# Quantised gated block: products ahead of minima, a split last up tile, reordered roundings and ten warming matmuls

## What was changed

All products of up and gate are issued ahead of the minima, which are then taken over four, four and three tiles at a time. The first tile's rounding and product are cut in two. All roundings of gate are issued ahead of those of up. The last half tile of up is computed in two parts of 256 columns, each with its own bank, eviction and column of the statistics. The first three pieces of the rounded product have their high part made right behind their rounding. `keep_warm` issues 10 matmuls instead of 16.

```diff
@@ -48,7 +48,7 @@
 LATE = STEPS - Q_AHEAD
 CAP = QMAX + 0.5 - 2.0 ** -6
 SIG_TOP = 11.090339630053647
-P_FIRST = 8
+LOWEST = ((0, 4), (4, 8), (8, FT))
 OQ_PIECES = [(0, 0, 2), (0, 2, 5), (0, 5, FT)] + [(b, *span) for b in range(1, B) for span in ((0, 5), (5, FT))]
 X2_AT = {60: (0, 1), 61: (2, 3), 62: (4, 5), 63: (6,)}
 EARLY = 4
@@ -531,12 +531,22 @@
                     pe.wait_ge(g_free, 2 * FT + 3)
                 if n >= 8:
                     pe.wait_ge(u_free, n - 7)
+                if n < 2 * FT - 1:
+                    for c in range(HC):
+                        mm = ffn_part(1, n // FT, n % FT, c, UP_BANK(n))
+                    mm.then_inc(u_mm, 1)
+            for half in range(2):
+                pe.wait_ge(u_free, 2 * FT + half - 8)
                 for c in range(HC):
-                    mm = ffn_part(1, n // FT, n % FT, c, UP_BANK(n))
+                    for n, (i, j) in enumerate(((0, 0), (0, 1), (1, 0))):
+                        mm = nc.tensor.matmul(banks[UP_BANK(2 * FT - 1 + half)][:, 0:256],
+                                              wgu[:, 2 * FT - 1, i, c * P:(c + 1) * P],
+                                              xq[:, j, c, 512 + half * 256:768 + half * 256],
+                                              start=c == 0 and n == 0, stop=c == HC - 1 and n == 2)
                 mm.then_inc(u_mm, 1)
-            pe.wait_ge(u_free, 2 * FT)
+            pe.wait_ge(u_free, 2 * FT + 1)
             pe.wait_ge(worst_out, 5)
-            keep_warm(16)
+            keep_warm(10)
 
             pe.wait_ge(wd_loaded, 16 * FT)
             for b in range(B):
@@ -715,13 +725,13 @@
                 rounded(gate_i[:, t, :], gate[:, t, :], QP).then_inc(p_round, 1)
 
             act.wait_ge(q_inv, 3)
-            for t in range(P_FIRST):
+            for t in range(FT):
                 p_rounded(t)
             act.wait_ge(q_inv, 4)
-            for t in range(FT):
+            rounded(up_i[:, 0, 0:512], up[:, 0, 0:512], QU).then_inc(u_round, 1)
+            rounded(up_i[:, 0, 512:TOK], up[:, 0, 512:TOK], QU).then_inc(u_round, 1)
+            for t in range(1, FT):
                 rounded(up_i[:, t, :], up[:, t, :], QU).then_inc(u_round, 1)
-                if t + P_FIRST < FT:
-                    p_rounded(t + P_FIRST)
 
             def oq_half(i):
                 b, first, end = OQ_PIECES[i]
@@ -731,7 +741,9 @@
             act.wait_ge(q_inv, 5)
             for i, (b, first, end) in enumerate(OQ_PIECES):
                 rounded(up_i[:, first:end, b * P:(b + 1) * P], up[:, first:end, b * P:(b + 1) * P], QO).then_inc(oq_round, 1)
-                if i >= 1:
+                if i < 3:
+                    oq_half(i)
+                elif i >= 4:
                     oq_half(i - 1)
             oq_half(len(OQ_PIECES) - 1)
 
@@ -1006,6 +1018,15 @@
                 lo(xq[:, 1, c, cols], x2t_i[:, c, cols], xq[:, 0, c, cols], 0.5).then_inc(xq_lo, 1)
             floor_of(QG, qc[:, QX, 9:10])
 
+            def evacuate_half(half):
+
+                n = 2 * FT - 1
+                part = banks[UP_BANK(n + half)][:, 0:256]
+                dve.wait_ge(u_mm, n + half + 1)
+                nc.vector.tensor_scalar(up[:, FT - 1, 512 + half * 256:768 + half * 256], part, 1.0, None,
+                                        ALU.mult, ALU.max, accum_out=stats[:, QU, 0, n + half:n + half + 1])
+                nc.vector.tensor_reduce(stats[:, QU, 1, n + half:n + half + 1], part, AX.X, ALU.min, negate=True).then_inc(u_free, 1)
+
             def evacuate(dst, q, n, bank, mm_sem, free_sem):
 
                 th, t = n // FT, n % FT
@@ -1057,9 +1078,11 @@
             dve.wait_ge(worst_red, 2)
             quantiser(QP, qc[:, QP, 1:2], -1.0)
             scale_of(QP, qc[:, QG, 10:11])
-            for n in range(FT + 1, 2 * FT):
+            for n in range(FT + 1, 2 * FT - 1):
                 evacuate(up, QU, n, UP_BANK(n), u_mm, u_free)
-            dve.wait_ge(u_free, 2 * FT)
+            evacuate_half(0)
+            evacuate_half(1)
+            dve.wait_ge(u_free, 2 * FT + 1)
             worst_of(QU, 2 * FT)
             dve.wait_ge(worst_red, 3)
             quantiser(QU, qc[:, QG, 1:2])
@@ -1067,19 +1090,20 @@
             chain(nc.vector.tensor_tensor(qc[:, QU, 10:11], qc[:, QU, 3:4], qc[:, QP, 3:4], ALU.mult))
             floor_of(QO, qc[:, QU, 10:11])
 
-            def product(t):
-                dve.wait_ge(u_round, t + 1)
-                dve.wait_ge(p_round, t + 1)
-                nc.vector.tensor_tensor_reduce(up[:, t, :], up_i[:, t, :], gate_i[:, t, :], 1.0, 0.0, ALU.mult, ALU.max,
-                                               stats[:, QO, 0, t:t + 1]).then_inc(o_prod, 1)
-
-            product(0)
-            for t in range(FT):
-                if t + 1 < FT:
-                    product(t + 1)
-                dve.wait_ge(o_prod, t + 1)
-                nc.vector.tensor_reduce(stats[:, QO, 1, t:t + 1], up[:, t, :], AX.X, ALU.min, negate=True).then_inc(o_stat, 1)
-            dve.wait_ge(o_stat, FT)
+            def product(t, first, end, col, rounds):
+                dve.wait_ge(u_round, rounds)
+                return nc.vector.tensor_tensor_reduce(up[:, t, first:end], up_i[:, t, first:end], gate_i[:, t, first:end], 1.0, 0.0,
+                                                      ALU.mult, ALU.max, stats[:, QO, 0, col:col + 1])
+
+            dve.wait_ge(p_round, FT)
+            product(0, 0, 512, FT, 1)
+            product(0, 512, TOK, 0, 2).then_inc(o_prod, 1)
+            for t in range(1, FT):
+                product(t, 0, TOK, t, t + 2).then_inc(o_prod, 1)
+            for k, (first, end) in enumerate(LOWEST):
+                dve.wait_ge(o_prod, end)
+                nc.vector.tensor_reduce(stats[:, QO, 1, k:k + 1], up[:, first:end, :], AX.XY, ALU.min, negate=True).then_inc(o_stat, 1)
+            dve.wait_ge(o_stat, len(LOWEST))
             worst_of(QO, FT)
             dve.wait_ge(worst_red, 4)
             quantiser(QO, qc[:, QO, 1:2])
```

## The computation

```python
def act_qdq(x, bits=16):
    qmax = 2 ** bits - 1
    mn = jnp.minimum(jnp.min(x), 0.0)
    mx = jnp.maximum(jnp.max(x), 0.0)
    scale = jnp.maximum((mx - mn) / qmax, 1e-12)
    zp = jnp.clip(jnp.round(-mn / scale), 0, qmax)
    q = jnp.clip(jnp.round(x / scale) + zp, 0, qmax)
    return (q - zp) * scale
...
    xq = act_qdq(x)                                   # 1024 rows x 512
    up = act_qdq(einsum('bsh,ih->bsi', xq, wu))       # 1024 rows x 1376
    gate = act_qdq(einsum('bsh,ih->bsi', xq, wg))
    sig = fixed_qdq(sigmoid(gate), 1.0 / 65536.0)
    gate = act_qdq(gate * sig)
    o = act_qdq(gate * up)
    return einsum('bsi,hi->bsh', o, wd)
```

## The kernel as it stood

| what | value |
|---|---|
| median of three runs | 842.85 us |
| the profiled execution, its time / its span | 840.5 us / 838.7 us |
| TensorE, VectorE, ScalarE busy, share of the span | 93%, 72%, 52% |
| 728.3 to 741.8, last up tiles: TensorE busy | 13.44 of 13.50 us |
| 741.8 to 745.4, quantiser of up: VectorE busy | 2.91 of 3.60 us |
| 745.4 to 772.9, roundings, products, minima: VectorE / ScalarE busy | 25.73 / 15.91 of 27.50 us |
| 772.9 to 778.4, quantiser of the products, warming: TensorE busy, granted clock | 5.21 of 5.50 us, 0.67 |
| 778.4 to 838.7, down: TensorE busy, granted clock | 57.01 of 60.30 us, 0.99 |

### Its profile

How to read it: one execution, slowest core, us unless ns; L and a number is a source line. 1 busy time by engine, 2 the same in 40 slices (tenths; PEclk the granted TensorE clock), 3 DMA queues, 4 the chain that set the end, 5 groups by cost and what they waited for, 6 DMA issues and landing times.

```text
span 838.7 us, 12575 instructions
## 1 busy us (share of the span) xinstructions
PE 780.6 (93%) x4747; PEld 464.9 (55%) x4747; DVE 600.7 (72%) x1110; ACT 435.4 (52%) x946; POOL 229.7 (27%) x366
## 2 busy tenths in 40 slices
PE   8998999999999999999999999998779999931998
PEld 3455566666666666666666666665334444410443
DVE  5874558778767778767778768998746459979431
ACT  6253456655656655655655655554532019763910
POOL 0210303456443355443356343442200000000000
PEclk9999999999999999999999999999999999975999
DMA  9221055866555666455666446987651000000010
GB/s 320 69 76 51 15 144 114 181 141 137 114 127 117 172 150 132 110 126 125 164 151 141 102 99 138 170 179 137 128 109 35 1 0 1 1 1 0 26 38 38
DMA packets 203436, 85.49 MB, mean 102 GB/s; under 512 B 170352, under 2 KB 186736, under 8 KB 203376
## 3 DMA queue, kind: packets, MB, share of 16 engines
q1 hardware_dynamic: 203376, 84.69, 44.1%
HBM read 31.72 MB, written 10.75 MB: 51 GB/s over the span
## 4 chain that ended last, share of the span: by engine, by line
PE 78%; DVE 9%; DMA 3%; POOL 3%; ACT 3%; issue 3%; SPq 1%; ACTq 0%; POOLq 0%; DVEq 0%
PE bank L323 22%; PE bank L499 14%; PE bank L437 11%; PE bank L413 8%; PE bank L423 8%; PE bank L550 7%; PE bank L441 6%; POOL arena L1112 2%; DMA arena<-in_x 2%; DVE arena L743 2%; ACT arena L675 1%; DVE arena L1073 1%; DMA arena<-in_w_units 1%; ACT arena L600 1%; DVE nraw L798 1%
## 5 line engine op out<-in xcount | busy, mean ns | idle before, releaser
L323 PE MATMUL bank<-arena 128*128 128x256 f16 (+1 forms) x1872 | 261.0, 292 | 4.9 <-DVE arena L743 3.4
L323 PEld LDWEIGHTS bank<-arena 128*128 128x128 f16 x1872 | 182.8, 98 | 87.0 <-DVE arena L743 5.4
L1112 POOL TENSOR_SCALAR arena<-arena,rsum 128x256 f32<-128x256 f32 x256 | 132.7, 518 | 311.6 <-DVE rsum L809 297.4
L743 DVE SCALAR_TENSOR_TENSOR arena<-bank,arena 128x512 f16<-128x512 f32 x168 | 114.6, 688 | 118.1 <-ACT arena L558 117.9
L743 DVE SCALAR_TENSOR_TENSOR arena<-arena 128x512 f16<-128x512 f32 (+5 forms) x196 | 171.0, 885 | 26.4 <-ACT arena L558 26.4
L558 ACT ACTIVATE arena<-bank 128x512 f16<-128x512 f32 x168 | 98.7, 598 | 168.1 <-PE bank L423 92.5
L558 ACT ACTIVATE arena<-arena 128x512 f16<-128x512 f32 (+6 forms) x172 | 135.2, 809 | 43.5 <-POOL arena L1112 18.6
L600 ACT ACTIVATE arena<-bank,nmax 128x256 f32<-128x256 f32 x256 | 117.6, 471 | 60.5 <-DVE nmax L801 60.5
L437 PE MATMUL bank<-arena 128*128 128x512 f16 x512 | 121.0, 379 | 1.3 <-ACT arena L558 1.2
L499 PE MATMUL bank<-arena 128*128 128x512 f16 x528 | 115.8, 383 | 2.1 <-DVE arena L743 2.1
L413 PE MATMUL bank<-arena 128*128 128x256 f16 x768 | 94.3, 273 | 2.8 <-DVE arena L743 2.8
(11 more groups left out here) (93 smaller groups left out, 482.6 us busy)
## 6 DMA issues: line engine op xcount, KB each, us to landing
arena<-in_w_units SPq DMA_DIRECT2D x33, 256.0 KB, 3.6
w_ready<-arena SPq DMA_DIRECT2D x33, 256.0 KB, 3.3
arena<-in_wq SPq DMA_DIRECT2D x32, 256.0 KB, 3.5
arena<-in_wo SPq DMA_DIRECT2D x32, 256.0 KB, 3.6
arena<-in_x SPq DMA_DIRECT2D x1, 2048.0 KB, 15.3
out<-arena SPq DMA_DIRECT2D x8, 256.0 KB, 2.0
arena<-in_wk SPq DMA_DIRECT2D x4, 256.0 KB, 4.6
arena<-in_ctx_t SPq DMA_DIRECT2D x4, 256.0 KB, 5.0
```

Source lines behind the costliest of these rows:

```text
L323: last = nc.tensor.matmul(bank, a(i, c), b(j, c), start=start and c == 0 and n == 0, stop=stop and c == chunks - 1 and n == 2)
L743: return nc.vector.scalar_tensor_tensor(out=dst, in0=src, scalar=scale, in1=part, op0=ALU.mult, op1=ALU.subtract)
L1112: done = nc.gpsimd.tensor_scalar(p_s[:, t % 2, :, hh, :], p_s[:, t % 2, :, hh, :], rsum[:, t % 2, hh:hh + 1], P_SCALE, ALU.mult, ALU.mult)
```

## A guess before measuring

The prediction took one chain through TensorE, VectorE and ScalarE, from the last up tile to down, to bound the kernel where the change acts. Gains of 0.3, 1.6 and 1.3 us sum to 3.2: 839.6 us, range 838.2 to 841.2.

## Timing with the edit

Run time stayed within half a per cent, down by 0.35%.

The changed kernel takes 838.82 us (median of 9 runs, 837.78 to 839.97) against 841.71 us (9 runs, 840.49 to 842.87): a ratio of 0.9965, 95% interval 0.9954 to 0.9976, so 2.9 us faster, with 2.0 to 3.9 us inside the interval. Both profiled executions are among the fastest of their kernels (840.5 and 837.78 us). The profiled span fell from 838.7 to 836.0 us, and its 2.7 us can be followed stage by stage.

A forecast was written before the change was run, and what follows sets the result against it.

The forecast's parts named there:

- three gains: Up tail 0.3 us, products and minima 1.6 us, down start 1.3 us; sum 3.2 us, nothing behind changing.
- 27.5 less 25.8: Products and minima, first up rounding to last minimum: 27.5 us before, 25.8 us forecast, gain given as 1.6 us.
- 778.43 less 777.05: Down start: sixteen warming matmuls end at 778.43, ten were to end near 777.05; gain given as 1.3 us.
- The up tail: VectorE behind the last up matmul: 0.8 us instead of 1.31, narrow matmuls 0.1 to 0.3 us longer; gain 0.3 us.
- the middle stage: Products and minima: first product after 0.85 us instead of 1.37, last ending about 14.0 us after start; gain 1.6 us.
- The long minima: Minima on VectorE: about 0.08 us of each is fixed, so three long ones take 11.8 us instead of 12.5.
- the start of down: Warming before down: ten matmuls end near 777.05 instead of sixteen at 778.43; gain 1.3 us.
- the high parts made earlier: Before down: the high part moved ahead brings the first low part from 777.11 to about 776.6.
- The way to slower: First down batch: clock falls back, 33 matmuls at 0.43 us, 7 us more: 846.7 us; slower by over 0.3%: 0.03.

## Looking back

### Why the time fell as forecast, and which steps were off

The kernel became 2.9 us faster (3.2 was forecast). The main cause is the removal of two things from the chain between up and down, neither of which is the new order of products and minima. First, rounding all of gate while ScalarE was waiting for up anyway took away the 0.93 us wait of the second product; done alone it shortened the stage from the first up rounding to the last minimum from 27.50 to 26.49 us, of the 26.19 that the whole change reaches. Second, ten warming matmuls instead of sixteen let the down products start 4.68 us after the last minima instead of 5.57; with sixteen put back into the changed kernel it was 6.86, in an execution whose clock also rose late. Those two edits alone, timed over 11 runs, gave 1.6 us (0.8 to 2.4), about half of the whole. The rest is the cut last up tile, 0.50 us, and the three long minima, 0.48 us when they were undone, less 0.14 us that the cut first tile cost.

The forecast was a sum of three gains, 0.3, 1.6 and 1.3 us; the profiles show 0.50, 1.31 and 0.89, together 2.70. That the sum came near is in part luck, as one gain was forecast too small and two too large. The forecast's own subtractions, 27.5 less 25.8 and 778.43 less 777.05, give 1.7 and 1.4 instead of 1.6 and 1.3. And the time of 839.6 us that it named started from a median of 842.85 over three runs, where nine runs have 841.71: so the measured 838.82 lies below it although the gain was smaller.

- The up tail (0.3 forecast, 0.50 measured) was mis-sized. The forecast let 24 matmuls of 256 columns cost 0.1 to 0.3 us more than twelve of 512; they took 2.63 us against 12 × 0.216 = 2.59. The eviction behind them took 0.79 us instead of 1.31, near the estimate of 0.8.
- In the middle stage (1.6 forecast, 1.31 measured) the step that failed is that cutting the first tile in two would cost nothing. The forecast rightly had the roundings pace the products, but let the last product end 14.0 us after the first rounding; it ended after 14.24. The first product did start earlier, 0.99 us behind the first rounding instead of 1.37. But ScalarE rounds one tile in 1.14 us and VectorE multiplies one in 1.14 us, so the second tile's rounding decides when the row of products goes on without idle time, and the cut puts one more instruction's fixed cost ahead of it: twelve roundings took 12.85 us, eleven uncut ones 12.56. With the first tile whole the products ended after 14.10 us and the stage took 26.05 us: the cut cost 0.14 us. What the forecast had right is that the three gate roundings in ScalarE's queue were in the way.
- The long minima were also sized too high: 12.5 us were to become 11.8, with a fixed cost of 0.08 us each; they became 11.9 to 12.0, and undoing them showed 0.06 us each. The Trainium skill, "VectorE: DVE Perf Modes", section "The TRN2 errata — SBUF-src ops pay a fixed extra latency per instruction", says that a large tile pays the latency between instructions once while small tiles pay it each time; the trace agrees, with 0.48 us for eight instructions less.
- At the start of down (1.3 forecast, 0.89 measured) the step that failed is the reading that "the first eight or nine run at 0.43 us, the later ones at half that". That was the one profile at hand: there the clock rose from 1.2 to 2.4 GHz 3.4 us after TensorE's first warming matmul. In the changed kernel it rose after about 4.2 us, in the run with sixteen put back after 5.9. The Trainium skill, "TensorE: Matmul & The Clock Gate", section "What's actually happening", says that the number of slow matmuls differs from run to run and is not to be fitted; these traces agree, with the rise at 3.4, 4.2 and 5.9 us. The size of the gain can be estimated without that number: whatever the rise, six matmuls less are six less at the full clock behind it, 6 × 0.216 = 1.30 us. A rise that comes 0.8 us later makes 0.8 us of work go at half speed, 0.4 us lost; 1.30 − 0.4 is the 0.89 seen between these two profiles. All eight profiles bear this out: 0.216 us for each of the 280 or 274 matmuls, warming and down together, and half the time up to the rise (3.4 to 5.9 us after TensorE's start) come within 0.12 us of the measured stretch. From the start of warming to the end of down the three profiles with sixteen show 62.2, 62.5 and 63.5 us and the five with ten 61.1 to 61.9, means 62.75 and 61.62. With that difference of 1.13 in place of 0.89 the three gains add up to 2.94 us, near the 2.9 of the medians.
- The forecast also credited the high parts made earlier. The first low part did come early, 0.9 us before warming ended, and so nobody waited for it. With the old order put back it came 0.48 us before, the down matmuls started at the same 4.75 us and took 57.49 us, as in a run with the new order (4.75 and 57.50).
- The way to slower, that TensorE would idle behind ten warming matmuls and the clock fall back for the whole first batch, did not happen: no idle time stands between warming and down, and the granted clock behind 775.75 is 1.00. In three other executions with ten warming matmuls down begins at half clock and takes 0.4 to 0.5 us more; there the clock had not yet risen, which is no fall.

What stays open is whether still fewer warming matmuls would gain more: the first piece was there 0.9 us before ten of them had ended. It was not tried. Nor was the cut last up tile run alone; its 0.50 us is read from the length of its stage, which agrees in all eight profiles.

### What to carry to other kernels

Look in an engine's queue for work that stands between two instructions of the chain and could have run in an earlier idle stretch of that engine: moving three roundings forward was the cheapest edit and the largest gain inside this stage. Cutting the first piece of a pipeline helps only if the next piece does not set the pace; where producer and consumer take the same time per tile, as here, the cut adds a fixed cost and gives nothing back. Choose the number of warming matmuls by when the first work behind them is ready, not by the moment at which one profile shows the clock rise.

### What the runs showed of the hardware that was not expected

The moment at which the granted clock rises after a pause of TensorE of about 30 us differs between executions of almost the same program: it came 3.4, 4.2, 5.3 and 5.9 us after TensorE's first matmul, in one execution each of the kernel before, the changed one, the one with the first tile whole and the one with sixteen warming matmuls put back. Each microsecond by which it comes later costs half a microsecond here, so that this alone moves the time of a run by about 1.3 us (a stretch of 62.2 us in one execution with sixteen warming matmuls, 63.5 in another). Matmuls of 256 columns cost almost no more per column than those of 512: 0.110 us each (24 in 2.63 us) against 0.216.
